# Rolling the gather loops of GpSimd in a four-layer graph network, with each chunk's indices copied into a small tile first

## The chip, the cores and the metric

The kernel runs as one program on one core of a Trainium2 chip. The metric is the time of one execution on the device, in microseconds; lower is better. Five engines work side by side and meet only at semaphores: PE (TensorE), DVE (VectorE), ACT (ScalarE), POOL (GpSimd) and SP (SyncE, which here only issues transfers). Each engine has a sequencer that reads its instructions in order, handles registers, branches and waits itself, and hands the rest to the engine behind it.

## What is computed

Four graph layers run one after another on the same graph: 100,000 nodes with 64 features, 50,000 edges sorted by destination. Each layer gathers rows by source node, combines them by destination, and adds the result to x. Cut to what matters here:

```python
h = relu(layernorm(x)); x = x + L0(h)   # two graph convolutions (stages a and b below)
h = relu(layernorm(x)); x = x + L1(h)   # relu(h[src] + edge_attr), segment sum (stage c)
h = relu(layernorm(x)); x = x + L2(h)   # 8 attention steps (stage d)
for k in range(8):
    e = leaky_relu(s1[src] + s2[dst]); a = edge_softmax(e, dst, n)
    h = segment_sum(h[src] * a[:, None], dst)
h = relu(layernorm(x)); x = x + L3(h)   # 10 propagation steps (stage e)
for step in range(10):
    m = (h * src_norm[:, None])[src]
    h = segment_sum(m, dst) * dst_norm[:, None]
```

Most nodes have no incoming edge, so later steps of L2 and L3 reach ever fewer nodes.

## The kernel before

The edges stand as 128 partitions by 392 columns, cut into 28 chunks of CH = 14 columns. One indirect DMA of POOL moves one column: 128 rows, whose numbers stand in one column of an index tile. A chunk is 14 such gathers into one of two slots (s = 0 and 1) of tile G, and chunks go in pairs, so a pair is 28 gathers. While POOL gathers into one slot, DVE computes on the other. DVE raises `used[s]` when it is through with a slot, ACT stores the slot's sums (`raw<-G`, `alt_d<-G`, `even_e<-G` and so on) and raises `raw_stored[s]`; POOL waits for both before it gathers into the slot again.

The places on POOL that the change touches, in the program's order:

- The lookup rounds (L672 to L705, `look_at` and `look_landed`): five rounds, each of which gathers flags for as many pairs as `short_cols` asks for: 7, 4, 2, 1 and 7 pairs, 42 chunks in all (588 gathers `X<-flagtab,X`). The gathers go straight from columns of `listI` to columns of `got`, both parts of the large tile X. In between, DVE goes on with the layer norm of the first layer and then waits for `look_done` at L1813.
- `sweep` (L830): the first pass of the stages a, b, c and d over the 18 chunks below SPLIT. The loop is written out in Python, so the program holds 252 gathers from `tab` with indices from `idxA`. Stage c has 10 chunks more, which gather edge attributes into `shared` (tile `ea`) with indices from `eidx`.
- `narrow_sweep` (L860): the 7 later steps of stage d and the 10 steps of stage e. The 14 pairs are written out, each under a `pool.If` that skips it when the step has fewer live columns. The live chunks are 18, 10, 6, 4, 2, 2, 2 in stage d and 18, 18, 10, 6, 4, 2, 2, 2, 2, 2 in stage e, 110 in all, with indices from `idxC`.

Other loops of POOL already have the other form. In `find` and `keep` (L641 and L649) a loop of 13 passes copies the 14 indices of a chunk into `idxs[:, s, :]`, waits for that copy on `pool_step`, issues 14 gathers (`pair<-lookup,idxs`), and copies the landed rows from `pair` to their place before the slot is used again. After a sweep POOL gathers two rows more (`tcar`, `FR`) in `front_sums`, waits for DVE and scatters one row in `front_rows`; in stage e ten scatters of finished rows (`out<-wide_block,oidx`) stand between. `last_row` sets the register with the bound of the row numbers. DVE has a rolled loop with a skip in `step_e` (L2722 and L2723), which passes over the pairs that a step leaves out.

## Time and profile before

| | |
|---|---|
| Median of 3 runs | 8381.18 us (8379.78 to 8382.7) |
| The profiled execution | 8379.78 us, its span 8378.1 us |
| POOL busy | 5656.5 us, 68% of the span |
| DVE busy | 5415.4 us, 65% |
| PE busy | 1686.8 us, 20% |
| Instruction transfers (queues q14, q8) | 243 packets, 2.04 MB |

The span is the time from the first to the last instruction, and the 1.7 us between it and the execution's own time lie around it. Busy leaves out what a sequencer does itself: register work, branches, waits. On POOL each indirect DMA is busy for about 1 us and is followed by 0.3 us in which POOL waits for nothing that the profile shows ("issue"), so POOL that issues gathers without a break reads as busy in about 77% of its time. Indices are given as tile names: `X<-flagtab,X` is a gather of flags into X by indices in X.

### The profile page before, as it was taken

To read this page: it belongs to the slowest core of one execution; us is meant where nothing else is said; L and a number is where in the kernel's file an instruction comes from. 1 tells how busy PE (TensorE), PEld (TensorE's weight loads), DVE (VectorE), ACT (ScalarE), POOL (GpSimd) and SP (SyncE) were. 2 spreads that over 40 slices of the span, in tenths; PEclk is the share of its full clock that TensorE was granted. 3 is DMA by queue.
4 is the path that set the end of the run, shared out by engine and by line. 5 is a ranking of instruction groups with operands and counts; after the bars stand their busy time and mean duration, and the time that the engine had idled before them with its cause. 6 is when DMAs were issued, how large, how long until landed. Compare 5 with 4: busy or idle time off the path is not lost.

```text
span 8378.1 us, 61926 instructions
## 1 busy us (share of the span) xinstructions
PE 1686.8 (20%) x7784; PEld 1230.3 (15%) x7784; DVE 5415.4 (65%) x18625; ACT 822.6 (10%) x2010; POOL 5656.5 (68%) x5478
## 2 busy tenths in 40 slices
PE   5744435310355135500022102000000000000000
PEld 1233324210244023400022101000000000000000
DVE  6778868758988634367788788666556664445520
ACT  0011112100122431100000000000006000000000
POOL 6777767656777767667677573666650767777767
PEclk8755555555555555555555555555555555555555
DMA  7034424310355433933444213243232222433310
GB/s 260 0 88 96 95 63 108 74 34 6 88 126 131 102 96 99 299 85 106 122 110 111 68 46 81 48 44 46 40 33 87 47 61 50 42 43 43 38 22 19
DMA packets 1198007, 661.31 MB, mean 79 GB/s; under 512 B 1057323, under 2 KB 1070560, under 8 KB 1195204
## 3 DMA queue, kind: packets, MB, share of 16 engines
q10 hardware_dynamic: 880608, 373.78, 16.4%
q0 software_dynamic: 174720, 155.54, 12.7%
q1 hardware_dynamic: 142436, 129.95, 5.2%
q14 instruction: 237, 1.94, 0.1%
q8 instruction: 6, 0.10, 0.0%
HBM read 236.69 MB, written 425.58 MB: 79 GB/s over the span
## 4 chain that ended last, share of the span: by engine, by line
POOL 46%; issue 22%; DVE 20%; DMA 7%; ACT 3%; DVEq 1%; POOLq 1%; ACTq 1%; SPq 0%; PE 0%
POOL G L575 20%; POOL X L575 12%; DVE G L2154 5%; POOL pair L575 5%; POOL seatmap L579 5%; POOL out L579 4%; ACT wide_block L1160 2%; POOL wide_block L575 1%; DVE xm L1648 1%; DVE st L1618 1%; DVE G L2466 1%; DMA raw<-G 1%; DMA G<-alt_d,idxC 1%; DMA G<-tab,idxA 1%; ACT rowsB L1160 1%
## 5 line engine op out<-in xcount | busy, mean ns | idle before, releaser
L575 POOL DMA_INDIRECT G<-tab,idxA x1008 | 1082.4, 1074 | 341.1 <-issue 322.1
L575 POOL DMA_INDIRECT X<-flagtab,X x588 | 624.1, 1061 | 231.4 <-issue 229.5
L575 POOL DMA_INDIRECT G<-alt_e,idxC x420 | 438.0, 1043 | 145.7 <-issue 133.1
L1309 PE MATMUL TR<-w4T,shared 128*128 128x64 f32 x2356 | 493.7, 405 | 156.3 <-ACT shared L1024 156.3
L575 POOL DMA_INDIRECT pair<-lookup,idxs x392 | 421.4, 1075 | 142.6 <-issue 118.4
L1309 PEld LDWEIGHTS TR<-w4T,shared 128*128 128x128 f32 x2356 | 480.2, 315 | 250.1 <-issue 250.1
L575 POOL DMA_INDIRECT X<-in_x,dst_gat x392 | 422.5, 1078 | 124.7 <-issue 124.7
L579 POOL DMA_INDIRECT seatmap<-vals,idxs x392 | 406.3, 1036 | 140.8 <-issue 116.7
L575 POOL DMA_INDIRECT G<-alt_d,idxC x392 | 402.4, 1026 | 138.7 <-issue 132.2
L1618 DVE BATCH_NORM_STATS2 st<-xin 128x6 f32<-128x64 f32 x3136 | 419.3, 211 | 112.4 <-issue 63.6
L1326 PE MATMUL HP<-ident,tcar 128*64 128x128 f32 (+1 forms) x21 | 8.7, 415 | 2268.3 <-DVEq L1543 2257.7
L1286 PE MATMUL TR<-ident,wide_block 128*128 128x128 f32 x882 | 219.2, 426 | 747.3 <-DVEq L1685 507.8
L1006 ACT ACTIVATE lnw<-lnw,lneps 128x14 f32<-128x14 f32 (+1 forms) x340 | 104.3, 307 | 2653.8 <-DVEq L1629 2603.7
L2633 DVE TENSOR_TENSOR G<-G,chn 128x320 f32<-128x320 f32 (+2 forms) x165 | 82.7, 534 | 412.7 <-DMA G<-alt_e,idxC 205.8
L1319 PE MATMUL TR<-w1Te,hT 64*128 64x64 f32 x1568 | 182.1, 420 | 778.2 <-ACT hT L1014 778.2
L2154 DVE SCALAR_TENSOR_TENSOR G<-G,chn 128x64 f32<-128x64 f32 x1092 | 312.6, 286 | 39.1
L575 POOL DMA_INDIRECT shared<-in_edge_attr,eidx x252 | 284.3, 1128 | 79.2 <-issue 78.9
L1326 PEld LDWEIGHTS HP<-ident,tcar 128*64 128x64 f32 (+1 forms) x21 | 3.2, 150 | 2271.6 <-issue 2271.6
L575 POOL DMA_INDIRECT G<-even_e,idxC x252 | 264.3, 1049 | 83.5 <-issue 74.4
L575 POOL DMA_INDIRECT G<-tab,idxC x252 | 261.4, 1037 | 79.7 <-issue 79.7
L579 POOL DMA_INDIRECT out<-X,dst_out x252 | 247.5, 982 | 97.6 <-issue 81.9
L1014 ACT ACTIVATE hT<-TR 128x512 f32<-128x512 f32 (+1 forms) x358 | 183.8, 537 | 1208.4 <-PE TR L1286 1120.0
(523 smaller groups left out, 7698.7 us busy)
## 6 DMA issues: line engine op xcount, KB each, us to landing
tab<-wide_block ACTq DMA_DIRECT2D x294, 448.0 KB, 3.8
tab<-rowsB ACTq DMA_DIRECT2D x98, 448.0 KB, 2.7
xin<-tab SPq DMA_DIRECT2D x84, 448.0 KB
raw<-G ACTq DMA_DIRECT2D x84, 448.0 KB
xin<-in_x SPq DMA_DIRECT2D x56, 448.0 KB, 5.0
tab<-wide_block ACTq DMA_DIRECT2D x2, 12544.0 KB, 55.5
out<-shared ACTq DMA_DIRECT2D x56, 448.0 KB, 5.9
staged<-wide_block SPq DMA_DIRECT2D x20, 1120.0 KB, 5.6
```

The costliest lines, as they stand in the source:

```text
L575: pool.indirect_dma_start(to, None, table, bass.IndirectOffsetOnAxis(ap=index, axis=0), bounds_check=bound, oob_is_err=False).then_inc(s, 16)
L579: pool.indirect_dma_start(table, bass.IndirectOffsetOnAxis(ap=index, axis=0), frm, None, bounds_check=bound, oob_is_err=False).then_inc(s, 16)
L1006: nc.scalar.activation(lnw[:, 4, 0:R], lnw[:, 3, 0:R], ACT.Sqrt, bias=lneps[:, 0:1], scale=1.0 / D).then_inc(sd_ready, 1)
L1014: last = nc.scalar.activation(hT[:, a:b, :].rearrange("p a b -> p (a b)"), T[:, a * P:b * P], ACT.Copy)
L1160: last = nc.scalar.activation(rows[s][:, j, :], part[:, j, :], ACT.Relu, bias=scales[:, s, 1, j:j + 1], scale=scales[:, s, 0, j:j + 1])
L1286: last = nc.tensor.transpose(T[:, q * P:(q + 1) * P], rows[:, 2 * q:2 * q + 2, :].rearrange("p a b -> p (a b)"), ident[:, :])
L1309: last = nc.tensor.matmul(T[:, r * D:(r + 1) * D], U[:, r % 2, r // 2, :], w4T[:, :], start=True, stop=True)
L1319: last = nc.tensor.matmul(T[:, at:at + D], hT[h * D:(h + 1) * D, r // 2, :], w[h * D:(h + 1) * D, :], start=True, stop=True)
L1618: last = v.bn_stats(st[:, r, :], xr[:, r, :])
L1648: v.tensor_tensor(xm[:, 0:R, :], to[:, :, 0:D], flat_rows(attn[:, k * D:(k + 1) * D], R), ALU.mult).then_inc(dve_step, 1)
L2154: v.scalar_tensor_tensor(G[:, s, j, 0:W], before, go[:, j:j + 1], G[:, s, j, 0:W], ALU.mult, ALU.add).then_inc(dve_step, 1)
L2466: end = v.tensor_tensor(g[:, a0:a1, :], g[:, a0:a1, :], wide(p_all[:, a0:a1], AW), ALU.mult)
```

## The change

In all three places the written-out loop becomes a loop of the sequencer (`pool.Fori`) over pairs. A chunk's indices cannot be addressed by a fixed column there, so ahead of each chunk POOL copies them to `idxs[:, s, :]` and waits for the copy. The lookup rounds gather into `look` and copy from there to `got` (`take`), as `find` and `keep` do. `narrow_sweep` tests in each of the 14 passes whether the pair is live. Nothing changes on PE, DVE, ACT and SP but line numbers.

```diff
             def look_at(c, s):
-                for j in range(c * CH, c * CH + CH):
-                    gather(got[:, j:j + 1], flagtab, listI[:, j:j + 1], looked[s])
-
-            def look_landed(s):
+                pool.tensor_copy(idxs[:, s, :], cols(listI, c)).then_inc(pool_step, 1)
+                pool.wait_ge(pool_step, r_step.more(1))
+                pool.sem_inc(pool_waited, 1)
+                last_row(flagtab)
+                for j in range(CH):
+                    gather(look[:, s, j:j + 1], flagtab, idxs[:, s, j:j + 1], looked[s])
+
+            def take(c, s):
                 pool.wait_ge(looked[s], r_lk[s].more(16 * CH))
+                pool.sem_inc(pool_waited, 1)
+                pool.tensor_copy(cols(got, c), look[:, s, :]).then_inc(pool_step, 1)
+                pool.wait_ge(pool_step, r_step.more(1))
                 pool.sem_inc(pool_waited, 1)
...
-                for i in range(1, NCH // 2):
-                    with pool.If(short_cols > i * (2 * CH)):
+                pool.reg_mov(at_turn, 0)
+                with pool.Fori(1, NCH // 2) as i:
+                    with pool.If(i * (2 * CH) < short_cols):
                         for s in (0, 1):
-                            look_landed(s)
+                            take(2 * i + (s - 2), s)
                             look_at(2 * i + s, s)
+                        pool.reg_add(at_turn, at_turn, 1)
+                last_turn = pool.snap(at_turn, min_val=0, max_val=NCH // 2 - 1)
                 for s in (0, 1):
-                    look_landed(s)
+                    take(last_turn * 2 + s, s)
                 pool.sem_inc(look_done, 1)
...
-                last_row(tab)
-                for c in range(SPLIT):
-                    s = c % 2
-                    pool.wait_ge(used[s], r_used[s].reg)
...
-                    for j in range(CH):
-                        to = gathered_rest if k == "d" and s == 1 and j >= HALF_CH else gathered[s]
-                        gather(G[:, s, j, 0:D], tab, idxA[:, c * CH + j:c * CH + j + 1], to)
...
+                with pool.Fori(0, SPLIT // 2) as i:
+                    for s in (0, 1):
                         pool.wait_ge(used[s], r_used[s].reg)
                         pool.sem_inc(pool_waited, 1)
                         r_used[s].skip(1)
+                        pool.wait_ge(raw_stored[s], r_raw[s].reg)
+                        pool.sem_inc(pool_waited, 1)
+                        r_raw[s].skip(16)
+                        pool.tensor_copy(idxs[:, s, :], cols(idxA, 2 * i + s)).then_inc(pool_step, 1)
+                        pool.wait_ge(pool_step, r_step.more(1))
+                        pool.sem_inc(pool_waited, 1)
+                        last_row(tab)
                         for j in range(CH):
...
+                            gather(G[:, s, j, 0:D], tab, idxs[:, s, j:j + 1], to)
...
-                last_row(table)
-                for i in range(NCH // 2):
-                    with pool.If(wide_to > i * (2 * CH)):
+                with pool.Fori(0, NCH // 2) as i:
+                    with pool.If(i * (2 * CH) < wide_to):
                         for s in (0, 1):
...
-                            if i == 0 and s == 0:
+                            pool.tensor_copy(idxs[:, s, :], cols(idxC, 2 * i + s)).then_inc(pool_step, 1)
+                            pool.wait_ge(pool_step, r_step.more(1))
+                            pool.sem_inc(pool_waited, 1)
+                            if s == 0:
                                 pool.wait_ge(f_stored, r_fs.reg)
                                 pool.sem_inc(pool_waited, 1)
+                            last_row(table)
                             for j in range(CH):
-                                at = (2 * i + s) * CH + j
-                                gather(G[:, s, j, 0:W], table, idxC[:, at:at + 1], rest if s == 1 and j >= HALF_CH else done[s])
+                                gather(G[:, s, j, 0:W], table, idxs[:, s, j:j + 1], rest if s == 1 and j >= HALF_CH else done[s])
```

The edge-attribute gathers of stage c change in the same way, with `eidx`. On POOL, the order of a narrow sweep of stage d before begins as follows (the table alt_d is the previous step's result); each pair stands in the program by itself, with a branch over it (REGISTER_ALU rows at L342 are the counts of the waits):

```order
L865 COMPARE_AND_BRANCH
L342 REGISTER_ALU x2
L575 DMA G<-alt_d,idxC 128x67 x14
L342 REGISTER_ALU x2
L575 DMA G<-alt_d,idxC 128x67 x14
L865 UNCONDITIONAL_BRANCH
```

What stands there now, from the loop's entry (L880) and its test (L881) to the second chunk's copy; ISA rows are register work:

```order
L880 UNCONDITIONAL_BRANCH
L880 ISA
L881 COMPARE_AND_BRANCH
L342 REGISTER_ALU
L342 ISA
L889 COPY idxs<-idxC 128x14
L337 REGISTER_ALU
L572 REGISTER_ALU
L575 DMA G<-alt_d,idxs 128x67 x14
L342 REGISTER_ALU
L342 ISA
L889 COPY idxs<-idxC 128x14
```

After these the second chunk's gathers and the branch back follow, and nothing else of the sweep: 14 pieces have become one, and each chunk has a COPY ahead of its gathers.

A pair of the lookup rounds, on POOL, before (L699 is the skip):

```order
L699 COMPARE_AND_BRANCH
L337 REGISTER_ALU
L575 DMA X<-flagtab,X 128x1 x14
L337 REGISTER_ALU
L575 DMA X<-flagtab,X 128x1 x14
L699 UNCONDITIONAL_BRANCH
```

And the first chunk of a pair inside the loop now:

```order
L337 REGISTER_ALU
L684 ISA
L684 COPY X<-look 128x14
L337 REGISTER_ALU
L674 ISA
L674 COPY idxs<-X 128x14
L337 REGISTER_ALU
L572 REGISTER_ALU
L575 DMA look<-flagtab,idxs 128x1 x14
```

L684 is the copy of landed flags in `take`, L674 that of the indices in `look_at`; both came in with the change.

## Rows read from the trace of the kernel before

**Rows 1.** The page: chain that ended last, share of the span by line.

```profile
POOL G L575 20%; POOL X L575 12%; DVE G L2154 5%; POOL pair L575 5%; POOL seatmap L579 5%; POOL out L579 4%; ACT wide_block L1160 2%; POOL wide_block L575 1%; DVE xm L1648 1%; DVE st L1618 1%; DVE G L2466 1%; DMA raw<-G 1%; DMA G<-alt_d,idxC 1%; DMA G<-tab,idxA 1%; ACT rowsB L1160 1%
```

**Rows 2.** Groups, POOL: count | busy us, mean ns | idle before, releasers.

```profile
L575 POOL DMA_INDIRECT G<-tab,idxA x1008 | 1082.4, 1074 | 341.1 <-issue 322.1 <-DMA alt_d<-G 12.3 <-DMA raw<-G 6.7
L575 POOL DMA_INDIRECT X<-flagtab,X x588 | 624.1, 1061 | 231.4 <-issue 229.5 <-DMA X<-flagtab,X 1.8
L575 POOL DMA_INDIRECT G<-alt_e,idxC x420 | 438.0, 1043 | 145.7 <-issue 133.1 <-DMA even_e<-G 6.8 <-DMA alt_e<-FR,fidx 4.0
L575 POOL DMA_INDIRECT G<-alt_d,idxC x392 | 402.4, 1026 | 138.7 <-issue 132.2 <-DMA even_d<-G 6.5
L575 POOL DMA_INDIRECT shared<-in_edge_attr,eidx x252 | 284.3, 1128 | 79.2 <-issue 78.9 <-DMA raw<-G 0.3
L575 POOL DMA_INDIRECT G<-even_e,idxC x252 | 264.3, 1049 | 83.5 <-issue 74.4 <-DMA even_e<-FR,fidx 7.9 <-DVEq L2648 0.9
L575 POOL DMA_INDIRECT G<-tab,idxC x252 | 261.4, 1037 | 79.7 <-issue 79.7
L575 POOL DMA_INDIRECT G<-even_d,idxC x224 | 230.6, 1029 | 74.2 <-issue 73.6 <-DMA alt_d<-G 0.6
```

**Rows 3.** Timeline of POOL, `find` loop: start, us, [idle before <-releaser].

```profile
657.29 1.00 POOL L575 DMA_INDIRECT pair<-lookup,idxs  x1 [0.30 <-issue]
658.30 0.21 POOL L652 COPY X<-pair 128x28 f32 x1
658.79 0.20 POOL L642 COPY idxs<-X 128x14 int32 x1 [0.28 <-POOL X L652]
659.84 1.02 POOL L575 DMA_INDIRECT pair<-lookup,idxs  x1 [0.85 <-POOL idxs L642]
```

**Rows 4.** Groups, POOL: the `find` loop's gathers and copies.

```profile
L575 POOL DMA_INDIRECT pair<-lookup,idxs x392 | 421.4, 1075 | 142.6 <-issue 118.4 <-POOL idxs L642 24.2
L642 POOL COPY idxs<-X 128x14 int32 (+1 forms) x28 | 8.7, 310 | 16.4 <-DMA lookup<-X 9.2 <-POOL X L652 7.1
L652 POOL COPY X<-pair 128x28 f32 (+1 forms) x28 | 8.3, 295 | 1.3 <-DMA pair<-lookup,idxs 1.2
```

**Rows 5.** Windows: length, busy of PE, PEld, DVE, ACT, POOL; stages c, d.

```profile
4128.00:4480.00 352.00, 79.66 (x560) 71.18 (x560) 280.24 (x782) 22.00 (x47) 273.38 (x243) 0.50 0.40 109
4759.00:5112.00 353.00, 0.00 (x0) 0.00 (x0) 281.41 (x912) 15.92 (x33) 267.08 (x252) 0.50 0.18 47
```

**Rows 6.** Waits, first pass of stage d: total us, times, longest.

```profile
POOL G L575 <- DMA alt_d<-G: 12.3, 12, 2.5
DVE xm L1648 <- DMA G<-tab,idxA: 23.9, 5, 20.3
```

**Rows 7.** Skip branches: ns min/median/max, first and last start.

```profile
L865 POOLq COMPARE_BRANCH  x13: 45/45/53, 7735.8 to 7744.4; - x13
L2723 DVEq COMPARE_BRANCH  x14: 50/56/63, 7792.3 to 7802.0; - x14
L983 POOLq COMPARE_BRANCH  x10: 45/45/45, 8359.6 to 8368.8; - x10
```

**Rows 8.** Timeline of POOL: the end and the starts of narrow sweeps.

```profile
7750.94 1.00 POOL L575 DMA_INDIRECT G<-alt_e,idxC  x1 [0.30 <-issue]
7776.81 1.31 POOL L575 DMA_INDIRECT G<-even_e,idxC  x1 [1.97 <-DMA even_e<-FR,fidx]
5874.81 1.28 POOL L575 DMA_INDIRECT G<-alt_d,idxC  x1 [4.89 <-issue]
7714.16 1.21 POOL L575 DMA_INDIRECT G<-alt_e,idxC  x1 [3.06 <-issue]
```

**Rows 9.** Waits of DVE for the end of the lookup rounds.

```profile
DVE X L1813 <- POOLq L705: 124.8, 5, 40.3
```

**Rows 10.** Timeline of POOL: longer issue gaps, rolled and written out.

```profile
202.57 0.99 POOL L579 DMA_INDIRECT seatmap<-vals,idxs  x1 [2.19 <-issue]
3148.77 1.00 POOL L575 DMA_INDIRECT G<-tab,idxA  x1 [1.94 <-issue]
```

More of the change, by code:

```diff
@@ L852, in sweep @@
                         r_used[s].skip(1)
-                        for j in range(CH):
-                            gather(ea[:, s, j, :], edge_attr, eidx[:, c * CH + j:c * CH + j + 1], edges_late[s])
+                        pool.wait_ge(raw_stored[s], r_raw[s].reg)
[5 more added lines that the diff above has]
+                        last_row(tab)
+                        for j in range(CH):
+                            to = gathered_rest if k == "d" and s == 1 and j >= HALF_CH else gathered[s]
+                            gather(G[:, s, j, 0:D], tab, idxs[:, s, j:j + 1], to)
+                if k == "c":
+                    with pool.Fori(SPLIT // 2, NCH // 2) as i:
+                        for s in (0, 1):
+                            pool.wait_ge(used[s], r_used[s].reg)
+                            pool.sem_inc(pool_waited, 1)
+                            r_used[s].skip(1)
+                            pool.tensor_copy(idxs[:, s, :], cols(eidx, 2 * i + s)).then_inc(pool_step, 1)
+                            pool.wait_ge(pool_step, r_step.more(1))
+                            pool.sem_inc(pool_waited, 1)
+                            last_row(edge_attr)
+                            for j in range(CH):
+                                gather(ea[:, s, j, :], edge_attr, idxs[:, s, j:j + 1], edges_late[s])
                 for s in (0, 1):
@@ L872, in narrow_sweep @@
                             r_raw[s].skip(16)
[L873 removed]
+                            pool.tensor_copy(idxs[:, s, :], cols(idxC, 2 * i + s)).then_inc(pool_step, 1)
+                            pool.wait_ge(pool_step, r_step.more(1))
+                            pool.sem_inc(pool_waited, 1)
+                            if s == 0:
                                 pool.wait_ge(f_stored, r_fs.reg)
                                 pool.sem_inc(pool_waited, 1)
+                            last_row(table)
                             for j in range(CH):
[L877 to L878 removed]
+                                gather(G[:, s, j, 0:W], table, idxs[:, s, j:j + 1], rest if s == 1 and j >= HALF_CH else done[s])
             def front_sums(table, at, last, W):
```

10 lines of the change are left out of this document (1 added, 9 removed).

## The prediction

> **What bounds the kernel now.** I read the chain of waits first, then POOL's groups, then POOL's timeline at the borders of chunks. In the chain, POOL's gathers hold the largest shares: 20% of the span for G, 12% for X, 5% for `pair` [rows 1]. Gathers into X are the 588 of the lookup rounds and 392 of rows of x; at 1.06 us each [rows 2] they are busy for some 1040 us, and 12% of the span is 1005, so the lookup rounds lie on the chain and not beside it. The groups show why: of the 1008 gathers from `tab`, 322.1 of 341.1 us of idle time is "issue", 0.32 us per gather, and waits for a DMA make up 19 us in all; the other groups read the same [rows 2]. POOL issues gathers back to back, one every 1.3 to 1.4 us, and nobody makes it wait inside a sweep. DVE waits for POOL instead: 124.8 us at the ends of the five lookup rounds [rows 9]. What is added to POOL between two chunks therefore moves everything behind it. The exception is the first pass of stage d, where DVE is busy 281.41 of 353 us and POOL waits for slots, 12.3 us in 12 waits [rows 5, 6].
>
> **How many chunks.** Gathers divided by 14 [rows 2]: 1008 give 72 chunks (18 in each first pass of a, b, c, d), 588 give 42 (lookup rounds), and 420 + 392 + 252 + 252 + 224 = 1540 give 110 (narrow sweeps). Of the 252 into `shared`, 140 are the 10 late chunks of stage c. That is 192 chunks with one new copy and 42 with two.
>
> **One copy.** The `find` loop shows the new form already. Two gathers in a row have 0.30 us between them. The copy of indices takes 0.20 us, and the next gather starts 0.85 us after it ends, since the sequencer stands at the wait until the copy is done and only then hands on gathers [rows 3]. So 0.20 + 0.85 - 0.30 = 0.75 us per chunk at best. With the loop's mean copy of 0.310 us and mean gap of 24.2 / 28 = 0.864 us [rows 4] it is 0.87 us. In `find` the gathers are stretched from 1.00 to a mean of 1.075 us, and DVE's work does the same to the copy. Where gathers are stretched less, by 0.03 to 0.05 us (narrow sweeps) [rows 2], I take 0.80; for a and b too. For c, whose gathers into `shared` are stretched most (1.128), 0.94.
>
> - Stages a and b: 36 x 0.80 = 28.8 us.
> - Stage c: 28 x 0.94 = 26.3 us.
> - Stage d, first pass: DVE and POOL hold each other up. A slot's gathers, DVE's work on both slots and the next gathers form a ring of two pairs (some 78 us) with two chunks' gathers in it, so it takes half of what POOL alone would, 9 x 0.85 = 7.7 us. The ends are 0, if DVE hides all, and 15.3, if POOL sets the pace.
> - Narrow sweeps: at the start of a step POOL waits for `f_stored` anyway, 1.97 us after the scatter [rows 8]. The first copy is issued ahead of that wait and ends inside it (0.20 us). That hides one copy in 16 of 17 steps (the first step of stage e has had its wait before). 94 x 0.80 = 75.2 us.
>
> **The lookup rounds.** 32 of the 42 chunks have a copy of landed flags ahead, then the copy of indices: 0.295 + 0.27 + 0.310 + 0.864 - 0.30 = 1.44 us [rows 4]; undisturbed it is 659.84 - 658.29 - 0.30 = 1.25 [rows 3]. 32 x 1.44 = 46.1. The first two chunks of each round have one copy: 10 x 0.87 = 8.7. The last copy of each round, with its wait, is 0.2 + 0.3 = 0.5 us ahead of `look_done`: 2.5. Together 57.3 us.
>
> **The skipped passes.** A narrow sweep of one pair now makes 13 passes of the loop for nothing. DVE's loop of this kind does 13 in 9.7 us, 0.75 us each; POOL's own, with a load in each pass, 9 in 9.2 us, 1.02 each [rows 7]. What hides them is that POOL's sequencer runs ahead. Before, its skip branches start at 7735.8 us, while the last gather that stands ahead of them starts only at 7750.94 [rows 7, 8]: 15 us, room for 9.8 and just for 13.3. Cost: nothing. If that cover were gone it would be 10 to 13 us in each of the five shortest steps of stage e.
>
> The Trainium skill, "Runtime: NRT & Kernel Launch", section on instruction fetch mechanics, says that a taken branch out of the window of fetched instructions stalls until a transfer brings them, and that full unrolling is preferred for it. The trace agrees for the written-out code: the 13 skips of a step, each over 28 gathers with their waits, took 8.6 us for 13 branches of 45 ns [rows 7]. For a small rolled loop DVE's even passes of 0.75 us speak against such a stall, so the sum has none.
>
> **What goes away.** After a branch back to the head of the written-out loops of steps the first gather comes later: 4.89 us instead of 1.97 in stage d, 3.06 instead of 1.97 in stage e [rows 8]. A short program should lose part of that. There are two such returns in d and three in e. I take the whole of it, 2 x 2.9 + 3 x 1.1 = 9.1 us gained; the other end is nothing. The gaps of some 2 us that come every 150 us or so stand in written-out and in rolled loops alike [rows 10]; they stay.
>
> **The sum.** 28.8 + 26.3 + 7.7 + 75.2 + 57.3 - 9.1 = 186.2 us. On the profiled execution's 8379.78 us (span 8378.1, and 1.7 around it) this is 8566.0; that execution lies 1.4 us below the median of the runs, so 8567 stands for both. Low end: 0.75 for each single copy (36 + 28 + 10 + 94 = 168 chunks, 126 us) and 50 us for the lookups, less 9.1: 8547. High end: 192 x 0.87 + 57.3 and no gain: 8604.
>
> A second rule bears on the copies. "SBUF — State Buffer", section "SBUF: two separate sides", in the Trainium skill says that a GpSimd instruction which meets a DVE instruction in the shared port waits until it has ended. If each of the 192 copies lost half of a 1.1 us operation of DVE, this would add 100 us. The rows of `find` give 0.11 us instead (0.310 against 0.20).
>
> **Rivals.**
> - *The skips are not hidden.* If each skipped pass, on its way back to the loop's head, paid what the return of a step loop pays, 1.1 or 2.9 us [rows 8], it would take 1.85 or 3.65 us with its own 0.75. Thirteen of them are 24 or 47 us against a cover of 15, and in stage e the ten scatters behind the sweep would start late. The skipped pairs of the ten steps are 5, 5, 9, 11, 12 and five times 13. At 1.85 us the part over 15 us is 2 + 5 + 7 + 5 x 9 = 59 us, at 3.65 us it is 3 + 3 + 18 + 25 + 29 + 5 x 32 = 238; stage d has waits of its own behind its sweeps. Time: 8626 or 8805. For it: the 8.6 us for 13 bare branches. Against it: DVE's 0.75 us. 8%. It is also what the rule on fetched instructions would make of this change.
> - *DVE sets the pace.* If POOL had slack in stages c, d and the later steps, as it nearly has in d, half of the 109 us there would be gone: 8512. The point of decision is DVE's time per pair against POOL's 39 us. In c it is busy 280 of 352 us, or 31 us per pair [rows 5]: POOL is a quarter slower already. 6%.
> - *Not slower.* The same carried through: the engine behind POOL's sequencer is kept fed across the copy's wait, so that a copy costs only what DVE's wait absorbs, nothing in sweeps and nothing in rounds, since DVE works there on its own tiles. Only the shorter way back is left: 8380 - 9 = 8371. It needs gathers to be queued past the wait. Rows 3 show the queue empty there: the gap of 0.85 us stands after each copy. 4%.
> - *The gathers themselves change*, as their index column now stands in a tile of 14 columns. `find` already reads such a tile at 1075 ns, against 1074 from `idxA` [rows 2, 4]. 2%, in either direction, 20 us.
>
> **How the numbers follow.** The forecast has 80%. The range is 8525 to 8620: below, the low end less some slack in the sweeps; above, the high end and passes that are exposed by some us. Between 1 and 2 in 10 is left outside. This kernel's measurement can tell 0.2%, 17 us. Faster: 2%. Within 17 us: 4%, the third rival's. Slower: 94%.
>
> **What would show it.** In the profile of the changed kernel: some 234 copies of indices and 42 of flags of 0.2 to 0.35 us on POOL; a gap of 0.85 us ahead of 1 gather in 14; first passes of a and b longer by 14 us each, of stage d by 8; lookup rounds longer by about 57 us in all; DVE's wait at the lookups' end longer. The gap between a narrow sweep's last gather and the scatter behind it should stay 0.30 us; if it is tens of us, the first rival is right. The prediction is wrong if copies mostly take over 0.5 us, or if DVE's waits shrink by what POOL has lost.

## The result

| | before | after |
|---|---|---|
| Median of 4 runs | 8381.43 us | 8540.23 us (8532.88 to 8546.38) |
| Span of the profiled execution | 8378.1 us | 8552.4 us |
| POOL busy | 5656.5 us | 5712.2 us |
| DVE busy | 5415.4 us | 5422.9 us |
| Instruction transfers, queue q14 | 237 packets, 1.94 MB | 123 packets, 1.00 MB |

The change makes the kernel slower by 158.8 us: the ratio is 1.0186, with a 95% interval of 1.0172 to 1.0200. The forecast was 8567 us, the range 8525 to 8620. The profiled execution of the changed kernel lies some 14 us above the median of its runs, so a comparison of the two traces has 174.3 us to explain, not 159.

The page's groups of POOL in the changed kernel answer to [rows 2]; the columns are the same:

```profile
L575 POOL DMA_INDIRECT G<-tab,idxs x1260 | 1317.7, 1046 | 453.9 <-issue 358.4
L575 POOL DMA_INDIRECT look<-flagtab,idxs x588 | 628.6, 1069 | 206.6 <-issue 170.2
L575 POOL DMA_INDIRECT G<-alt_e,idxs x420 | 441.3, 1051 | 151.0 <-issue 120.3
L575 POOL DMA_INDIRECT G<-alt_d,idxs x392 | 403.7, 1030 | 138.9 <-issue 115.2
L575 POOL DMA_INDIRECT G<-even_e,idxs x252 | 264.7, 1050 | 92.0 <-issue 73.2
```

Here the 1260 gathers from `tab` are the 1008 and the 252 of before. Those two groups together were busy 1082.4 + 261.4 = 1343.8 us; now it is 1317.7. Gathers from `tab` have become 26 us cheaper, which nothing in the prediction said. Their idle time is 453.9 us against 341.1 + 79.7 = 420.8. The waits show what has been added, first of POOL, then of DVE (total us, times, longest):

```profile
POOL G L575 <- POOL idxs L889: 81.3, 89, 1.0
POOL G L575 <- POOL idxs L853: 62.0, 69, 1.0
POOL look L575 <- POOL idxs L674: 36.4, 42, 1.0
DVE X L1832 <- POOLq L716: 185.5, 5, 54.0
```

A gather behind a copy of indices waits 0.90 us in the mean (62.0 / 69). The last line answers to [rows 9]: DVE now waits 185.5 us at the ends of the five lookup rounds where it waited 124.8.

From the first gather of each stage in the two traces one gets where the 174 us arise. Each line gives how much later the next part starts than before, and how much of that is new:

| Part | next part starts later by | added here | predicted |
|---|---|---|---|
| ahead of the lookup rounds | -2.8 | -2.8 | 0 |
| lookup rounds | 58.2 | 61.0 | 57.3 |
| rows of x, first scatters | 62.5 | 4.3 | 0 |
| stages a and b, first passes | 75.4 | 12.9 | 28.8 |
| stage c | 76.0 | 0.6 | 26.3 |
| stage d, first pass | 84.7 | 8.7 | 7.7 |
| stage d, 7 narrow steps | 118.2 | 33.5 | 66.1 for the 17 steps |
| stage e, 10 narrow steps | 173.9 | 55.7 | (with the line above) |

Three lines miss: a and b by 16 us, c by 26 us, and the narrow steps by 23 us the other way.

A chunk border in stage b of the changed kernel, on POOL's and DVE's timeline, answers to [rows 3] (start, us, idle before and releaser; "..." stands for lines left out):

```profile
3732.63 0.21 POOL L853 COPY idxs<-idxA 128x14 int32 x1
3733.71 1.03 POOL L575 DMA_INDIRECT G<-tab,idxs  x1 [0.87 <-POOL idxs L853]
3734.16 0.28 DVE L2173 SCALAR_TENSOR_TENSOR G<-carry,chn,G 128x64 f32<-128x64 f32 x1 [3.22 <-DMA G<-tab,idxs]
...
3735.04 1.01 POOL L575 DMA_INDIRECT G<-tab,idxs  x1 [0.31 <-issue]
```

The form is that of `find`: copy 0.21 us, gap 0.87, less the 0.30 that stood there before, so 0.78 us. The 17 borders inside stage b have a mean of 0.79 us. In c the copies are longer (mean 451 ns in the sweep) and a border is 1.1 us. The border costs about what it was said to cost. What it costs the stage is another thing, and that is what the experiments were for.

### The profile page after: what moved, and what is told of

It is laid out like the page before. It is cut to its first block, busy times and chain, and to the rows that moved or that the text cites. A ratio compares the mean times of both kernels' runs of the same rounds, so it can differ in the third digit from the quotient of the medians.

```text
span 8552.4 us, 64167 instructions
## 1 busy us (share of the span) xinstructions
PE 1658.7 (19%) x7784; PEld 1201.8 (14%) x7784; DVE 5422.9 (63%) x18625; ACT 822.9 (10%) x2010; POOL 5712.2 (67%) x5754
## 4 chain that ended last, share of the span: by engine, by line
POOL 37%; DVE 28%; issue 21%; DMA 7%; ACT 3%; POOLq 1%; PE 1%; DVEq 1%; ACTq 1%; SPq 0%
POOL G L575 16%; POOL look L575 7%; DVE G L2173 5%; POOL pair L575 5%; POOL seatmap L579 5%; POOL out L579 4%; DVE st L1637 2%; ACT wide_block L1179 2%; DVE G L2163 1%; DMA G<-tab,idxs 1%; DVE xm L1654 1%; POOL wide_block L575 1%; DVE wide_block L1658 1%; DVE xm L1667 1%; DVE G L2485 1%
## 5 line engine op out<-in xcount | busy, mean ns | idle before, releaser
L575 POOL DMA_INDIRECT G<-tab,idxs x1260 | 1317.7, 1046 | 453.9 <-issue 358.4
L575 POOL DMA_INDIRECT look<-flagtab,idxs x588 | 628.6, 1069 | 206.6 <-issue 170.2
L575 POOL DMA_INDIRECT G<-alt_e,idxs x420 | 441.3, 1051 | 151.0 <-issue 120.3
L575 POOL DMA_INDIRECT G<-alt_d,idxs x392 | 403.7, 1030 | 138.9 <-issue 115.2
L1328 PE MATMUL TR<-w4T,shared 128*128 128x64 f32 x2356 | 465.3, 388 | 157.3 <-ACT shared L1043 157.3
L1328 PEld LDWEIGHTS TR<-w4T,shared 128*128 128x128 f32 x2356 | 451.9, 298 | 249.5 <-issue 249.5
L575 POOL DMA_INDIRECT G<-even_e,idxs x252 | 264.7, 1050 | 92.0 <-issue 73.2
L1654 DVE SCALAR_TENSOR_TENSOR xm<-lnw,xin 128x320 f32<-128x320 f32 (+1 forms) x672 | 278.0, 469 | 34.0 <-DVE lnw L1646 25.8
L1338 PEld LDWEIGHTS TR<-w1Te,hT 64*128 64x128 f32 x1568 | 173.3, 327 | 861.6 <-issue 861.6
```

The lines of the kernel that those rows point to most:

```text
L575: pool.indirect_dma_start(to, None, table, bass.IndirectOffsetOnAxis(ap=index, axis=0), bounds_check=bound, oob_is_err=False).then_inc(s, 16)
L1328: last = nc.tensor.matmul(T[:, r * D:(r + 1) * D], U[:, r % 2, r // 2, :], w4T[:, :], start=True, stop=True)
L1338: last = nc.tensor.matmul(T[:, at:at + D], hT[h * D:(h + 1) * D, r // 2, :], w[h * D:(h + 1) * D, :], start=True, stop=True)
L1654: v.scalar_tensor_tensor(xm[:, a0:a1, :], wide(m_sum[:, a0:a1]), -0.5, xr[:, a0:a1, :], ALU.mult, ALU.add)
```

## The experiments

Each was compared with runs of the kernel before on the same chip, whose median there was 8396 us in the first group (e1 to e4), 8395 in the second (e5 to e7) and 8392 in the third (e8 to e10). "Over before" is the difference of medians. Where traces are compared, "before" is the trace of [rows 1 to 10], which was taken with the result's runs (median 8381 us) and not with these: parts that an experiment leaves alone differ between such traces too. The narrow steps of the stages d and e, for one, are 10.6 us longer in e1's trace and 3.0 us longer in e2's, though neither changes them. Lengths of one sweep, from its first gather to the end of its last, are steadier (stage b 348.3 us before, 349.7 in e1 and 350.2 in e3, which leave it alone).

### e1 to e3: each of the three parts alone

e1 takes over only the lookup rounds:

```diff
-                for j in range(c * CH, c * CH + CH):
-                    gather(got[:, j:j + 1], flagtab, listI[:, j:j + 1], looked[s])
+                pool.tensor_copy(idxs[:, s, :], cols(listI, c)).then_inc(pool_step, 1)
+                pool.wait_ge(pool_step, r_step.more(1))
...
+                    gather(look[:, s, j:j + 1], flagtab, idxs[:, s, j:j + 1], looked[s])
```

> Only the lookup rounds are rolled and copied (look_at, take); sweep and narrow_sweep are as before. Theory A (every copy stands on POOL's path with its wait): the 58 us that the lookup rounds gained in the changed kernel's trace come back whole, 8381 + 58 = 8439. Theory B (the rounds' delay is partly hidden later, behind the layer norm that DVE, PE and ACT do beside the gathers of x): well under 8425.

8456.65 us, 60.8 over before, ratio 1.0075 (1.0058 to 1.0092). In its trace DVE's wait for the end of the rounds is 182.9 us against 124.8, so 58.1 longer: the rounds' whole cost appears as DVE's wait. Theory A holds.

e2 takes over only the first passes (`sweep`):

```diff
-                for c in range(SPLIT):
...
-                        gather(G[:, s, j, 0:D], tab, idxA[:, c * CH + j:c * CH + j + 1], to)
+                with pool.Fori(0, SPLIT // 2) as i:
...
+                        pool.tensor_copy(idxs[:, s, :], cols(idxA, 2 * i + s)).then_inc(pool_step, 1)
+                        pool.wait_ge(pool_step, r_step.more(1))
...
+                            gather(G[:, s, j, 0:D], tab, idxs[:, s, j:j + 1], to)
```

> Only the first passes of stages a to d (82 chunks, one copy each) are rolled and copied. In the changed kernel's trace they moved the start of what follows by 9 (a), 4 (b), 1 (c) and 9 us (d). Theory A (stage c is paced by DVE and costs nothing; in a and b the gathers become shorter since they fall on other moments of DVE's work): 8381 + 23 = 8404, with stage c longer by 1 us and the gathers of a and b at a mean of 1.02 to 1.03 us. Theory B (each copy costs the 0.80 to 0.94 us that I had predicted, and the changed kernel's trace fell low by chance): 8381 + 63 = 8444.

8411.86 us, 16.0 over before, ratio 1.0023 (1.0013 to 1.0032): 82 chunks (18 in each of four passes, 10 late ones in c) at 0.20 us each, where the border alone shows 0.78. The prediction's 62.8 for these parts is out by a factor of four, and the cause lies in the first passes themselves, since nothing else was changed here. Theory A's 23 us is the nearer one; the mean of a gather fell to 1.016 us in a and 1.022 in b.

e3 takes over only `narrow_sweep`:

```diff
-                for i in range(NCH // 2):
-                    with pool.If(wide_to > i * (2 * CH)):
+                with pool.Fori(0, NCH // 2) as i:
+                    with pool.If(i * (2 * CH) < wide_to):
...
+                            pool.tensor_copy(idxs[:, s, :], cols(idxC, 2 * i + s)).then_inc(pool_step, 1)
+                            pool.wait_ge(pool_step, r_step.more(1))
```

> Only narrow_sweep (17 steps, 110 chunks) is rolled and copied. Theory A (0.8 to 1.0 us for each copy after the first of a step, skipped passes hidden, shorter returns to the loops' heads): the 89 us of the changed kernel's trace, 8381 + 89 = 8470, and a gap of 0.30 us between the last gather of a step of stage e and the scatter behind it. Theory B (skipped passes cost something): over 8480, with that gap above 1 us.

8472.15 us, 76.3 over before, ratio 1.0093 (1.0076 to 1.0110); 66.1 by the prediction's sum, 89 by the expectation. The gap between the last gather of a one-pair step and the scatter behind it stays 0.30 us in its trace, so theory B falls.

The parts add up: 60.8 + 16.0 + 76.3 = 153.1 us. They do not hide one another.

### e4: a second copy per chunk in the first passes

If POOL or DVE had a fixed slack in the first passes, doubling the cost would show its size. On e2's kernel:

```diff
                         pool.tensor_copy(idxs[:, s, :], cols(idxA, 2 * i + s)).then_inc(pool_step, 1)
                         pool.wait_ge(pool_step, r_step.more(1))
                         pool.sem_inc(pool_waited, 1)
+                        pool.tensor_copy(vals[:, s, :].bitcast(i32), cols(idxA, 2 * i + s)).then_inc(pool_step, 1)
+                        pool.wait_ge(pool_step, r_step.more(1))
+                        pool.sem_inc(pool_waited, 1)
```

(and the same ahead of the late chunks of stage c).

> As the kernel with rolled first passes alone, but each of the 82 chunks there has a second copy of its indices to an unused tile, with a wait of its own, ahead of its gathers: about 0.5 us more delay (copy 0.2, wait 0.3). Theory A (DVE paces stage c; a and b depend on where the gathers fall in DVE's work): stage c grows by under 6 us against one copy; a and b by 9 us each at an even price, but anything from 0 to 14 if the gathers fall otherwise; d by about 4. In all 8404 + 15 to 30. Theory B (a copy and a wait cost the same everywhere): 82 x 0.5 = 41 us more than with one copy, 14 of them in stage c.

8475.95 us, 80.1 over before and 64 over e2. Both theories miss: the first copy cost 16 us and the second 64, though a border shows only 0.36 us more (from the first copy's start to the next gather 1.44 us here, 1.08 with one copy), 30 us in 82 chunks. The other half is in the gathers: in the four sweeps together they are busy some 33 us longer than in e2. Here is POOL's group of gathers in stage b in the kernel before (busy us, mean ns, idle):

```profile
L575 POOL DMA_INDIRECT G<-tab,idxA x252 | 268.6, 1066 | 83.4 <-issue 80.0 <-DMA raw<-G 3.4
```

In the changed kernel:

```profile
L575 POOL DMA_INDIRECT G<-tab,idxs x252 | 258.1, 1024 | 90.9 <-issue 70.8 <-POOL idxs L853 15.9 <-DVEq L2277 2.7
```

And in e4:

```profile
L575 POOL DMA_INDIRECT G<-tab,idxs x252 | 272.0, 1079 | 91.9 <-issue 73.4 <-POOL vals L845 14.5 <-DMA raw<-G 4.0
```

One copy makes the 252 gathers 10.5 us cheaper, and a second makes them dearer again by 13.9. So a gather's length depends on when it starts. Timelines of POOL and DVE show on what. In the kernel before, stage b:

```profile
3648.40 1.09 DVE L2255 TENSOR_TENSOR agg<-G,xin 128x896 f32<-128x896 f32 x1
3648.59 1.78 POOL L575 DMA_INDIRECT G<-tab,idxA  x1 [0.30 <-issue]
...
3657.93 1.09 DVE L1639 SCALAR_TENSOR_TENSOR wide_block<-xm,lnw 128x896 f32<-128x896 f32 x1
3658.60 1.30 POOL L575 DMA_INDIRECT G<-tab,idxA  x1 [0.30 <-issue]
...
3667.57 1.09 DVE L2255 TENSOR_TENSOR agg<-G,xin 128x896 f32<-128x896 f32 x1
```

DVE's addition runs until 3649.49. The gather that starts 0.19 us into it ends at 3650.37, 0.88 us after DVE's end; the one at 3658.60 ends at 3659.90, 0.88 us after L1639's end (3659.02). An undisturbed gather takes 1.00. So a gather that starts under such an instruction stands still until that has ended, and then needs 0.88 us more. Here this is called a hold. In the changed kernel's stage b:

```profile
3719.67 1.00 POOL L575 DMA_INDIRECT G<-tab,idxs  x1 [0.30 <-issue]
3719.78 1.09 DVE L2274 TENSOR_TENSOR agg<-G,xin 128x896 f32<-128x896 f32 x1
...
3720.98 1.00 POOL L575 DMA_INDIRECT G<-tab,idxs  x1 [0.30 <-DVEq L2277]
...
3729.31 1.09 DVE L1658 SCALAR_TENSOR_TENSOR wide_block<-xm,lnw 128x896 f32<-128x896 f32 x1
...
3730.31 1.01 POOL L575 DMA_INDIRECT G<-tab,idxs  x1 [0.31 <-issue]
...
3739.08 1.09 DVE L2274 TENSOR_TENSOR agg<-G,xin 128x896 f32<-128x896 f32 x1
```

The same additions, but the gather starts 0.11 us ahead of one and goes through undisturbed, and the next starts 0.11 us after its end. The copy has moved POOL's grid of gathers against DVE's work. From one L2255 to the next it is 3667.57 - 3648.40 = 19.17 us before and 3739.08 - 3719.78 = 19.30 us after: a border that costs 0.78 us has made the chunk 0.13 us longer. In e4:

```profile
3666.07 0.20 POOL L842 COPY idxs<-idxA 128x14 int32 x1
3666.45 0.19 POOL L845 COPY vals<-idxA 128x14 int32 x1 [0.17 <-POOL idxs L842]
3667.51 1.02 POOL L575 DMA_INDIRECT G<-tab,idxs  x1 [0.87 <-POOL vals L845]
...
3672.60 1.09 DVE L2267 TENSOR_TENSOR agg<-G,xin 128x896 f32<-128x896 f32 x1
3672.78 1.78 POOL L575 DMA_INDIRECT G<-tab,idxs  x1 [0.30 <-issue]
...
3693.32 1.09 DVE L2267 TENSOR_TENSOR agg<-G,xin 128x896 f32<-128x896 f32 x1
```

The gather is back under the addition with 1.78 us, and the chunk takes 3693.32 - 3672.60 = 20.72 us.

Counted over stage b from the records of both engines, gathers of over 1.05 us: before, 17 that start under L2255 (1.54 us in the mean) and 17 that start under L1639 (1.30); in the changed kernel 2 and 2 (L2274 and L1658 there); in e4 16 (1.74 us) and 12 (1.30). In the whole kernel before, 1057 indirect DMAs (gathers and scatters) take over 1.05 us, and 1042 of them end 0.83 to 0.93 us after the end of the DVE instruction under which they started. That the rest of a DVE instruction sets a gather's length is also what e8 shows, where that instruction is shortened.

Only some instructions of DVE do this. Counted are gathers that start with more than 0.15 us of the instruction to go. Of 202 under the statistics of L1618, 80 under the addition of L1716, which reads one operand from PSUM (tile TR), and 56 under the reduction of L1651, two take over 1.05 us. Of 155 under L1639 it is 153. Nearly all that hold read two tensors from SBUF. But the short ones of this kind, L2144 and L2154 with 64 or 67 columns and 0.3 us, hold next to nothing (of 234 gathers none takes over 1.07 us), and one with a single tensor input does hold, the 16-bit TENSOR_SCALAR of L1593 (80 of 104 lengthened, to some 1.1 us). "SBUF — State Buffer", section "SBUF: two separate sides", in the Trainium skill has this as a lock: a DVE instruction with two SBUF inputs holds the port it shares with GpSimd against a GpSimd instruction that reads SBUF. The trace agrees for instructions of 0.4 us and more, with 1.78 us against 1.00 for a gather that meets it at its start. Why the short ones hold nothing is open.

### Stage c: who sets the end

The prediction took the 72 us in which DVE is not busy in the stretch of c of [rows 5] as DVE waiting for POOL. The waits of DVE in the stage's 18 chunks from `tab` say otherwise. In the kernel before (total us, times, longest):

```profile
DVE G L2310 <- DMA G<-tab,idxA: 32.0, 2, 21.3
```

In the changed kernel:

```profile
DVE G L2329 <- DMA G<-tab,idxs: 33.1, 2, 22.0
```

In e4:

```profile
DVE G L2322 <- DMA G<-tab,idxs: 47.7, 7, 22.4
```

Only two of the 18 chunks find DVE waiting, the first ones, before and after alike. In the others a chunk's rows have landed before DVE comes to them, and its end follows from DVE's own work. But the lead of POOL is small. POOL's group of gathers in these 18 chunks, before and then in the changed kernel:

```profile
L575 POOL DMA_INDIRECT G<-tab,idxA x252 | 284.9, 1130 | 84.1 <-issue 82.9 <-DMA raw<-G 1.2
L575 POOL DMA_INDIRECT G<-tab,idxs x252 | 271.1, 1076 | 92.2 <-issue 73.8 <-POOL idxs L853 16.0 <-DMA raw<-G 2.4
```

The 27 borders inside c, copy and gap less 0.30, come to some 29 us. The gathers from `tab` are busy 13.8 us less, and the 140 of the late chunks 7.7 less (161.5 to 153.8). So 21.5 us come back in the gathers, as in stage b, and POOL's way from the first gather of c to the end of the last late one grows by only 5.9 us. That much is taken out of its wait at the end, where it gathers the two rows behind the sweep. POOL's timeline there in the kernel before:

```profile
4720.43 1.00 POOL L575 DMA_INDIRECT tcar<-raw,fidx  x1 [19.65 <-DMA raw<-G]
```

In the changed kernel:

```profile
4796.18 1.01 POOL L575 DMA_INDIRECT tcar<-raw,fidx  x1 [14.15 <-DMA raw<-G]
```

5.5 us of the wait are gone, and the next stage starts only 0.6 us later. At the last chunk DVE's first use of its rows (L2310, in the changed kernel L2329) starts 9.0 us after the end of the last gather before and 3.5 after the change, and where DVE has to wait for rows, as at the border in b above, it is 1.5. So POOL had some 7.5 us of lead there, and 2 are left (estimates from these rows). In e4 the lead is used up: DVE waits in seven chunks, the sweep grows from 370 us (e2's first to last gather) to 383, and stage c as a whole takes 21 us longer than in e2, where theory A had said under 6. The change cost nothing in c because the gathers paid most of it back; DVE's pace covered only the last 5.5 us.

### e5: the changed kernel once more, on the experiments' chip

> The changed kernel once more, unchanged, as the measure for the others of this call and for the spread of its traces: 8530 to 8550 us. Its profiled execution was 14 us above the median of its runs; if that is scatter, this trace lies elsewhere in the same range.

8547.16 us, 152.2 over before, ratio 1.0186 (1.0169 to 1.0203), against the 153.1 us of the three parts. Its profile has the first passes as long as the first trace has them: stage b 351.6 us from first to last gather, there 351.7.

### e6: the copies without the loops

Here the loops stay written out as before, and only the copies are added; a lookup chunk has the copy of indices, but no copy of flags:

```diff
+                    pool.tensor_copy(idxs[:, s, :], idxA[:, c * CH:c * CH + CH]).then_inc(pool_step, 1)
+                    pool.wait_ge(pool_step, r_step.more(1))
+                    pool.sem_inc(pool_waited, 1)
                     for j in range(CH):
...
-                        gather(G[:, s, j, 0:D], tab, idxA[:, c * CH + j:c * CH + j + 1], to)
+                        gather(G[:, s, j, 0:D], tab, idxs[:, s, j:j + 1], to)
```

> The kernel before with its loops written out as they were, and only the copy of each chunk's indices with its wait added (42 in the lookup rounds, 82 in the first passes, 110 in the narrow sweeps); no copy of landed flags, no loop of the sequencer. Theory A (the copies with their waits are the cost, rolling is next to free): lookups 42 x 0.8 = 34, first passes 24, narrow sweeps 89 + some 8 for the slower returns: 8381 + 155 = 8536. Theory B (the loops' own branches and register work are the cost): near 8381 + 50.

8511.89 us, 116.9 over before, ratio 1.0142 (1.0125 to 1.0159), 35 less than e5. The difference lies in the lookup rounds: DVE's wait for them is 152.6 us here and 185.5 in the changed kernel, 33 us. Some 20 of these are the second copy (0.54 us with its wait in the mean, 32 times, and 0.5 us ahead of `look_done`, 5 times; an estimate from the groups), and 9.9 are in the 588 gathers, busy 618.7 us here and 628.6 there. In the sweeps and the narrow steps the form makes no difference: a takes 350.1 us against 351.0 in e5, b 351.4 against 351.6, c 370.0 against 370.1, d 359.1 against 361.2, and the narrow steps of d and of e take 33.1 and 52.1 us more than before against 32.8 and 51.9. There the cost is that of the copies with their waits, a loop of the sequencer costs nothing, and half as many bytes of instructions give nothing back. In the lookup rounds loop and second copy came in together and are not separated. The total is 38 us under theory A's 155 and 67 over theory B's 50; it is the lengths that decide.

### e7: the copy without its stall

On the kernel before, the first passes (without the late chunks of c) and the narrow sweeps get their copies, but each is issued one chunk ahead, so that its wait has long been met:

```diff
+                    copied()
...
+                    if c + 1 < SPLIT:
+                        copy_ahead(idxA, c + 1)
                     for j in range(CH):
...
+                        gather(G[:, s, j, 0:D], tab, ahead[:, c % 4, j:j + 1], to)
```

> The kernel before, written out, with a copy of the indices in the 72 chunks of the first passes that gather rows and in the 110 of the narrow sweeps, but each copy is issued one chunk ahead, before the 14 gathers of the chunk before it, into one of four slots, so that its wait is long over when the sequencer comes to it. Theory A (most of a copy's price is the sequencer standing at the wait, 0.55 us of 0.8): what is left is 0.2 to 0.25 us of POOL per chunk, 146 chunks that count: 8381 + 30 to 40. Theory B (the copy itself, or its meeting with DVE, is the price): 8381 + 100 or more.

8410.74 us, 15.8 over before, ratio 1.0021 (1.0011 to 1.0031). The border in its trace:

```profile
3040.57 1.01 POOL L575 DMA_INDIRECT G<-tab,pair  x1 [0.30 <-issue]
3041.59 0.20 POOL L833 COPY pair<-idxA 128x14 int32<-128x14 int32 x1
3041.95 1.02 POOL L575 DMA_INDIRECT G<-tab,pair  x1 [0.16 <-issue]
```

The copy of 0.20 us lies in the 0.30 us that POOL spends between two gathers anyway; from the end of one gather to the start of the next it is 0.37 us. 182 copies in this form cost 15.8 us, 0.09 each, half of what theory A gave them (30 to 40). So of the 0.78 us of a border, 0.2 is the copy's own and mostly hidden, and the rest is the wait, behind which the next gather starts 0.87 us after the copy's end.

### e8 to e10: DVE's long instructions in three

If gathers are held by DVE's instructions of 1.09 us, shorter ones should hold them less. e8 divides norm's last one:

```diff
-                v.scalar_tensor_tensor(to, xm[:, 0:R, :], 0.0, wide(rs), ALU.max, ALU.mult).then_inc(dve_step, 1)
+                for a0, a1 in (PARTS if R == CH else [(0, R)]):
+                    end = v.scalar_tensor_tensor(to[:, a0:a1, :], xm[:, a0:a1, :], 0.0, wide(rs[:, a0:a1]), ALU.max, ALU.mult)
+                end.then_inc(dve_step, 1)
```

> The kernel before with one edit: norm's last VectorE instruction of a chunk (L1639, 128x896, 1078 ns mean, 228 times, two SBUF inputs) is issued as three instructions over columns 0:5, 5:10 and 10:14. The output is the same. Theory A (a gather that starts on GpSimd while VectorE reads two SBUF operands is held until that instruction ends, and then takes 0.877 us): 155 gathers start under L1639 before and take 1.463 us in the mean, 0.46 us too long, 71 us in all; with thirds of about 0.41 us each the hold is at most 0.41 us less 0.13, so that a gather that starts there takes about 1.1 us, and some 50 us of POOL's busy time go. VectorE pays about 0.14 us more per chunk. Where gathers set the pace (stages a, b, d, the lookups) the time falls, where VectorE does (stage c, first layers) it grows by a few us: whole kernel 15 to 45 us shorter. Theory B (how long VectorE's instruction is has nothing to do with it; the long gathers follow some other rhythm): the means of the gathers stay where they are (stage b 1.064 us) and the kernel is 0 to 30 us longer by the added instructions of VectorE.

8399.89 us, 8.2 over before, ratio 1.0011 (1.0002 to 1.0021). The size for one gather is as theory A has it: those that start under L1640 with over 0.15 us to go take 1.11 us in the mean (1.46 under L1639), and stage b gets 5.7 us shorter from first to last gather, 342.6 against 348.3, its gathers 1038 ns in the mean against 1066. The saving for the kernel is not, and the time falls into theory B's range: 247 gathers now start there where 155 did, gathers under other instructions of DVE take over part of the rest, and DVE pays for the split. Its three pieces take 200.5 + 93.7 us where the undivided took 244.6, 50 us more for the 224 chunks of `wide_block` alone. In stage a the mean of a gather even rises, from 1.039 to 1.045 us. POOL's excess over 1.00 us per indirect DMA falls only from 286 to 278 us in the whole kernel.

e9 divides two more: L2210, the addition of stage a, and L2255, which stands in a function called `stage_c` (the expectation's "stage c" is that name) and runs, as the timeline above shows, in stage b:

```diff
-                v.tensor_tensor(mixed[s][:, :, :], G[:, s, :, 0:D], own[:, s, :, :], ALU.add).then_inc(dve_step, 1)
+                for a0, a1 in PARTS:
+                    end = v.tensor_tensor(mixed[s][:, a0:a1, :], G[:, s, a0:a1, 0:D], own[:, s, a0:a1, :], ALU.add)
+                end.then_inc(dve_step, 1)
```

> e8's edit and the same for L2210 (the sum of stage a and b's own rows, 1092 ns) and for the first sum of stage c (L2255). The output is the same. Theory A: a further 5 to 15 us shorter than e8, the mean of a gather in stages a and b near 1.01 us. Theory B: as long as e8 or up to 10 us longer.

8399.65 us, 8.0 over before, ratio 1.0012 (1.0003 to 1.0022), the same as e8: the step's forecast of 5 to 15 us fails, and theory B holds. The mean of a gather is 1.048 us in a and 1.034 in b, not 1.01. Its timeline in stage a shows why:

```profile
3050.30 1.23 DVE L2213 TENSOR_TENSOR xm<-G,xin 128x320 f32<-128x320 f32 x3
3050.48 1.18 POOL L575 DMA_INDIRECT G<-tab,idxA  x1 [0.30 <-issue]
3051.67 1.09 DVE L2217 TENSOR_TENSOR xm<-xm,chn 128x896 f32<-128x896 f32 x1
3051.97 1.67 POOL L575 DMA_INDIRECT G<-tab,idxA  x1 [0.30 <-issue]
```

The gather under the divided addition takes 1.18 us instead of 1.78, is through 0.6 us sooner, and the next one starts under the undivided multiplication behind it and is held there: 1.67 us. In the kernel before, the gather of 1.78 us lasted so long that the next one started only 0.05 us before the multiplication ended, and was not held:

```profile
3057.67 1.78 POOL L575 DMA_INDIRECT G<-tab,idxA  x1 [0.31 <-issue]
3058.72 1.09 DVE L2213 TENSOR_TENSOR agg<-agg,chn 128x896 f32<-128x896 f32 x1
3059.76 1.00 POOL L575 DMA_INDIRECT G<-tab,idxA  x1 [0.30 <-issue]
```

A hold that is shortened lets the next gather into the next hold.

e10 adds e2's copies to e9:

> e9's kernel with the first passes' part of the change (the index columns copied to idxs ahead of each chunk's 14 gathers, and loops that are rolled), which alone cost 16.0 us on the kernel before. The output is the same. Theory A (part of the copies' cost was paid back, since the later start of a chunk's gathers moves them off VectorE's long instructions): with those instructions in three there is little left to be paid back in stages a and b, so the step from e9 to this is more than 16 us, some 20 to 32. Theory B (the copies are cheap for another reason, as by slack in these stages): the step is again 13 to 19 us.

8426.25 us, 34.6 over before and 26.6 over e9, in theory A's 20 to 32. e2's same edit had cost 16.0. The intervals of the two runs leave that step uncertain by some 15 us to either side, so the stages say more. In stage b the sweep from first to last gather grows by 11.4 us (341.2 to 352.6), close to the 18 x 0.78 = 14.0 of the borders; on the kernel before it had grown by 2.9 (348.3 to 351.2 in e2). In stage a it is not so: the sweep grows by 6.7 us here (343.9 to 350.6), where it had grown by 8.9 (341.6 to 350.5 in e2). The split instructions had left more to be paid back in a, not less.

What decides in both is how much the gathers change. The 252 gathers of b are busy 1.6 us less in e10 than in e9, and 11.0 less in e2 than before; those of a 7.9 and 5.8 less. 14.0 less these is 12.4 and 3.0 us for b, 6.1 and 8.2 for a, against the 11.4, 2.9, 6.7 and 8.9 measured. So the borders' price less what comes back in the gathers gives each sweep within 1 us. How much comes back was foreseen for b in e10, and not for a.

None of these kernels is faster than the kernel before.

## Why the prediction was right, and where it was not

**Direction and total: right.** POOL's chain sets the time outside stage c, and copies with waits lengthen it, each by about the price forecast. 8540 lies in the range, 27 us below the forecast. Of the terms, three are off.

**The lookup rounds, 57.3 us: right.** The parts show 61.0, DVE's wait 60.7, and e1 alone 60.8. Their gathers are 4.5 us longer than before (628.6 against 624.1), which was in no term.

**Stages a and b, 28.8 us: the term was too large, 12.9 in the trace.** The price of a border was right (0.78 against 0.80), but the sum kept the gathers' mean at what it had been. The prediction saw that DVE stretches gathers in `find` and the copies with them; it did not see that this stretch is a hold at a gather's start, so that moving the starts changes it. In a the mean fell from 1.039 to 1.018 us, in b from 1.066 to 1.024: 5.5 and 10.5 us in 252 gathers. The rule on the shared port stood in the prediction, applied to the 192 copies and set aside by the rows of `find`; what it bears on here are the kernel's 5303 indirect DMAs.

**Stage c, 26.3 us: wrong, 0.6 in the trace.** Two steps failed. The larger is the one of a and b: the gathers' length was kept as it was, and 21.5 us came back in it. The other is the sentence that POOL paces c, a quarter slower than DVE, read from a busy time of 280 of 352 us. DVE's two waits of 32.0 us in all were the line to read: busy time leaves out the small gaps between dependent instructions, some 40 of the 72 us here, so an engine can set the pace at 80% busy. That covered 5.5 us, and there was little more to be had. The rival that DVE sets the pace was right for this stage, but POOL was only some 7 us ahead: without the shorter gathers about 20 us of the 29 would have come through (an estimate from these rows; e4 shows what comes when POOL's lead is gone). In d's first pass the rival had already been counted, and in the narrow steps it did not hold.

**Stage d's first pass, 7.7 us: right,** 8.7 in the trace.

**The narrow sweeps, 75.2 less 9.1 us: too small,** 89.2 in the trace and 76.3 in e3. Three sizes were off. The first copy of a step was to be hidden by the wait for `f_stored`; in stage e it is, in stage d it is not. POOL's timeline of the changed kernel, first a start in d, then in e:

```profile
6119.93 1.03 POOL L579 DMA_INDIRECT even_d<-FR,fidx  x1 [7.36 <-DVEq L2579]
6122.57 0.90 POOL L889 COPY idxs<-idxC 128x14 int32 x1 [1.61 <-issue]
6124.49 1.05 POOL L575 DMA_INDIRECT G<-even_d,idxs  x1 [1.03 <-issue]
...
7943.98 0.99 POOL L579 DMA_INDIRECT even_e<-FR,fidx  x1 [0.30 <-DVEq L2407]
7945.31 0.19 POOL L889 COPY idxs<-idxC 128x14 int32 x1 [0.34 <-issue]
7947.01 1.25 POOL L575 DMA_INDIRECT G<-even_e,idxs  x1 [1.50 <-DMA even_e<-FR,fidx]
```

In d the first gather comes 3.53 us after the scatter, where it came 2.28 to 2.69 in a step without a return before; in e it is 2.05 against 1.97. In d POOL has just been waiting 7.36 us for DVE ahead of the scatter, the copy starts only 1.61 us behind it and takes 0.90. That its sequencer therefore had nothing ready is the likely reason; it was not tried. The returns to the loops' heads did shorten, from 4.89 to 3.54 us in d and from some 3.1 to 2.06 in e, some 6 us together instead of 9.1. Over all 16 step starts that follow a scatter directly the sum is 43.0 us before and 43.4 after: copies lost there what the returns gave. For the rest, a border was 0.262 + 0.91 - 0.30 = 0.87 us (group of L889, and 81.3 us over 89 waits), not 0.80. e3 and the trace differ by 13 us on this part, about as much as that execution lies above the median. Part of it is in the 1540 narrow gathers, busy 1596.6 us before, 1598.8 in e3's trace and 1604.7 in this one; the rest is open.

**The skipped passes, nothing: right.** The sequencer's branches of a one-pair step in e (count, ns min/median/max, first and last start):

```profile
L881 POOLq COMPARE_BRANCH  x13: 50/50/50, 7912.1 to 7919.3; - x13
```

The end of that sweep on POOL's timeline:

```profile
7921.32 1.01 POOL L575 DMA_INDIRECT G<-alt_e,idxs  x1 [0.30 <-issue]
7922.64 1.26 POOL L579 DMA_INDIRECT out<-wide_block,oidx  x1 [0.30 <-issue]
```

From the first to the last of the thirteen branches it is 7.2 us, 0.60 a pass, and the last starts 2 us before the last gather does; the scatter follows after the usual 0.30. The first rival needed 1.85 us a pass and falls. That the loops' code comes late is no cause either: e6, without loops, has sweeps and narrow steps of the same length.

**The third rival,** that copies cost nothing, falls with e1; it would be nearly right for copies whose wait is already met (e7). **Gathers that themselves change** was given 2% for the wrong reason, a tile of 14 columns. They did change, by up to 55 ns in a stage's mean and 26 us in all gathers from `tab`, because of when they start.

That the total came within 27 us owes something to errors of both signs: against the trace's 174 us the 186.2 had 42 us too much in a, b and c, and too little in the narrow steps (23), the lookups (4) and the scatters before stage a (4).

## What to carry to other kernels

Read who waits for whom in each stage before a border's cost is multiplied by its count: DVE busy 80% of a stage with no wait for gathers paces it. Then read how large the other's lead is: in stage c it was some 7 us, too little for 29 us of copies. Where GpSimd's indirect DMAs run beside DVE instructions like L1639 and L2255, their mean duration depends on phase, that is, on where in DVE's work they start. So an edit that shifts starts by some tenths of a microsecond is worth a measurement, and a saving or a loss per chunk may come back as the reverse. In this kernel a small copy on GpSimd is nearly free if it is issued a chunk ahead of its wait, and costs 0.8 to 0.9 us if the next gather waits for it.

## What was not expected of the hardware

- Indirect DMAs of GpSimd are held by DVE at their start: 0.88 us from the end of DVE's instruction to the end of the gather, 1.00 us undisturbed, 1.78 for the one shown. A gather that has run for 0.11 us when such an instruction starts is not held, and neither is DVE's instruction (1.09 us).
- Dividing the holding instruction does not divide the loss (e8, e9): the next gather meets the next instruction.
- Rolling the loops of the sweeps and narrow steps cost and gained nothing (e6): 123 instead of 237 instruction packets, a skipped pass of POOL's sequencer in 0.60 us, and the sequencer at the first skip 9 us, some seven gathers, before the last gather ahead of it starts.
